# Last stage of a four-stage image network: values by one 1x1 matmul and nine taps on other engines, projection copies on ScalarE

### What does this kernel compute?

```python
def _L3_conv_ref(x, w_hidden, b_hidden, w_dw, b_dw, w_out, b_out):
    PS = 8
    hidden = _conv(x, w_hidden) + b_hidden[None, :, None, None]          # 1x1, 32 -> 192 channels
    dw = _conv(hidden, w_dw, groups=w_dw.shape[0], padding='SAME') + b_dw[None, :, None, None]   # 3x3 depthwise
    q, k, v = jnp.split(dw, 3, axis=1)                                   # 64 channels each
    q_fft = jnp.fft.rfft2(q_patch)                                       # 8x8 patches
    k_fft = jnp.fft.rfft2(k_patch)
    out = jnp.fft.irfft2(q_fft * k_fft, s=(PS, PS))
    output = v * out
    output = _conv(output, w_out) + b_out[None, :, None, None]           # 1x1, 64 -> 32 channels
    return output
...
x = x + _L3_conv_ref(_gn(x), ...)
```

### Which lines change?

The values no longer come from the combined product. TensorE only applies the 1x1 convolution, from `xp`, for two images at a time: `hidden(s, u)` is one matmul of 480 columns (five rows of 96) with weights `wv` of 128x128, four to a strip, into `hps`. ScalarE adds the hidden bias and writes it into `hv`, a strip of ten rows with borders. This runs two strips ahead of the strip that uses it. The 3x3 depthwise part is nine taps over `hv`:
- image pair 0, on VectorE: one `tensor_scalar` (tap 0 and the bias), then eight `scalar_tensor_tensor` that add a scaled shifted `hv` to `vsb`, 768 elements each (`taps`);
- image pair 1: ScalarE scales the shifted `hv` (`scale`, nine instructions of 768 elements; the first writes `vsb`, the others one of two buffers `part`), and GpSimd adds `part` to `vsb` (`sums`, eight instructions). `scale` t waits for sum t-2, since there are two buffers.

The taps run one strip ahead. `take` moves from VectorE to ScalarE. The output bias goes into `residual`, which becomes a `scalar_tensor_tensor`, and L2000 goes. Before the first strip, 8 `hidden` matmuls and all nine taps of strip 0 are done in the new block, on all four engines. The transfers of `xs` stay as they are; they now wait for the last `project` of the strip before the last, not for its last `values`. `stage_norm` loads two more small constants. The weights `wk` shrink from 192 to 128 columns.

```diff
+            def _(pool):
+                def sums(s, i):
+                    for t in range(1, TAPS):
+                        wait(pool, scaled, s, TAPS, t + 1)
+                        wait(pool, summed, s, TAPS - 1, t - 1)
+                        nc.gpsimd.tensor_tensor(vsb[i][:, 1, :], vsb[i][:, 1, :], part[t % 2][:, :], ALU.add).then_inc(summed, 1)
 ...
             def _(act):
+                def take(s, j):
+                    m = j % 2
+                    wait(act, qk_done, s, NPP, j + 1)
+                    wait(act, spec_done, s, NPP, j - 1)
+                    nc.scalar.copy(qk[m][:, :, :].rearrange("p b n -> p (b n)"), qps[m][:, :]).then_inc(qk_sb, 1)
 ...
+                    wait(act, hidden_done, s, 4, u + 1)
+                    if u == 0:
+                        wait(act, tapped, s, TAPS, -TAPS)
+                        wait(act, scaled, s, TAPS, -TAPS)
 ...
+                    nc.scalar.activation(hv[i][:, a, 5 * h + first:5 * h + rows, 1:W + 1],
+                                         hps[:, first * W:rows * W].rearrange("p (r c) -> p r c", c=W),
+                                         ACT.Identity, bias=tap[:, TAPS + 1:TAPS + 2]).then_inc(hidden_sb, 1)
 ...
+                        if t == 0:
+                            wait(act, hidden_sb, s, 4, 4)
+                            wait(act, vo_done, s, NPP, -NPP)
 ...
+                        else:
+                            wait(act, summed, s, TAPS - 1, t - 2)
+                            nc.scalar.activation(part[t % 2][:, :].rearrange("p (r c) -> p r c", c=W), at, ACT.Copy, scale=tap[:, t:t + 1]).then_inc(scaled, 1)
 
                 def body(s, i, n, first, last):
-                    values(s, 0)
-                    values(s, 1)
-                    for j in range(NPP):
-                        spectra(s, j)
-                        if j == 4:
-                            values(s, 2)
-                            values(s, 3)
+                    take(s, 0)
+                    take(s, 1)
+                    hidden(s + 2, i, 0)
+                    spectra(s, 0)
+                    for j in range(2, NPP):
+                        take(s, j)
+                        scale(s + 1, 1 - i, ((), (), (0, 1), (2, 3), (4, 5), (6, 7))[j])
+                        spectra(s, j - 1)
+                        if j == 3:
+                            hidden(s + 2, i, 1)
+                    hidden(s + 2, i, 2)
+                    spectra(s, NPP - 1)
+                    scale(s + 1, 1 - i, (8,))
+                    hidden(s + 2, i, 3)
+                for s in range(2):
+                    for u in range(4):
+                        hidden(s, s, u)
+                    if s == 0:
+                        scale(0, 0, range(TAPS))
                 strips(act, body)
 ...
             def _(dve):
 ...
+                        if t == 0:
+                            nc.vector.tensor_scalar(to, at, tap[:, 0:1], tap[:, TAPS:TAPS + 1], ALU.mult, ALU.add).then_inc(tapped, 1)
+                        else:
+                            nc.vector.scalar_tensor_tensor(to, at, tap[:, t:t + 1], to, ALU.mult, ALU.add).then_inc(tapped, 1)
 ...
                 def body(s, i, n, first, last):
-                    take(s, 0)
                     if not first:
-                        weigh(s + (-1), NPP - 1)
+                        weigh(s + (-1), 1 - i, NPP - 1)
                         residual(s + (-1), 0)
-                    take(s, 1)
+                    taps(s + 1, 1 - i, (0,))
                     if not first:
                         residual(s + (-1), 1)
-                    for j in range(NPP):
+                    taps(s + 1, 1 - i, (1,))
+                    multiply(s, 0)
+                    for j in range(1, NPP):
+                        taps(s + 1, 1 - i, ((), (2,), (3, 4), (5,), (6, 7), (8,))[j])
                         multiply(s, j)
-                        if j + 2 < NPP:
-                            take(s, j + 2)
-                        if j >= 1:
-                            weigh(s, j - 1)
+                        weigh(s, i, j - 1)
 ...
             def _(pe):
-                def values(s, i, v, then=None):
-                    h, a = v // 2, v % 2
-                    wait(pe, v_sb, s, 4, v)
-                    for b in range(2):
-                        for dy in range(3):
 ...
+                def hidden(s, u, then=None):
+                    a, h = u % 2, u // 2
+                    if then is not None:
+                        may_forward(s + (-2), then)
+                    if not there(s):
+                        return
+                    wait(pe, hidden_sb, s, 4, u)
+                    nc.tensor.matmul(hps[:, 0:5 * W], wv[:, a, :], xp[:, ds(s * TR + 5 * h, 5), 1:W + 1], start=True, stop=True).then_inc(hidden_done, 1)
 ...
+                for s in range(2):
+                    for u in range(4):
+                        hidden(s, u)
                 pe.wait_ge(wk_ready, 2)
                 strips(pe, body)
```

131 lines of the change are left out of this document (86 added, 45 removed).

### What does the profiler show before the change?

One profiled execution on the slowest core, in us unless ns is written; L12 is line 12 of the kernel. 1 busy time (PEld: TensorE's weight loads), 2 busy tenths in 40 slices (PEclk: granted clock), 3 DMA queues, 4 the chain that ended last, 5 costly groups with the idle time before them and its releaser, 6 DMA issues. The chain is left out here.

```text
span 2115.6 us, 60272 instructions
## 1 busy us (share of the span) xinstructions
PE 1883.8 (89%) x22133; PEld 1312.7 (62%) x22133; DVE 1280.4 (61%) x2688; ACT 1129.5 (53%) x3617; POOL 737.5 (35%) x671
## 2 busy tenths in 40 slices
PE   5699999999999998279999999768757999999999
PEld 3566666666666666045556655467735777777776
DVE  5178888888888888356788888652462222222222
ACT  2378888888888887266777778400121111111111
POOL 0078787887878876122323333000000000000000
PEclk9889999999999999578999999955778999999999
DMA  4401000000000000565676665250002211121110
GB/s 166 135 19 29 27 28 23 27 28 26 25 26 27 26 25 16 141 164 159 185 186 190 185 191 160 52 98 5 16 15 58 65 46 36 36 62 47 36 36 16
DMA packets 164175, 150.05 MB, mean 71 GB/s; under 512 B 60070, under 2 KB 151340, under 8 KB 163935
## 3 DMA queue, kind: packets, MB, share of 16 engines
q1 hardware_dynamic: 164014, 147.88, 26.3%
HBM read 83.18 MB, written 45.89 MB: 61 GB/s over the span
## 5 line engine op out<-in xcount | busy, mean ns | idle before, releaser
L412 ACT ACTIVATE at_probs<-at_sc,at_nmx 128x196 f32<-128x196 f32 x1152 | 473.8, 424 | 114.1 <-DVE at_nmx L358 114.0
L340 POOL TENSOR_TENSOR at_probs<-at_probs,at_rs 128x784 f32<-128x784 f32 x288 | 430.5, 1495 | 152.6 <-DVE at_rs L363 152.5
L358 DVE TENSOR_REDUCE at_nmx<-at_sc 128x4 f32<-128x784 f32 x288 | 277.7, 964 | 122.3 <-PE at_sc L436 122.3
L447 PE MATMUL at_pt<-at_ident,at_probs 128*98 128x128 f32 x2304 | 311.3, 278 | 40.7 <-DVE at_pts L368 40.1
L447 PEld LDWEIGHTS at_pt<-at_ident,at_probs 128*98 128x98 f32 x2304 | 241.0, 128 | 141.5 <-POOL at_probs L340 78.9
L436 PE MATMUL at_sc<-at_kw,at_qw 32*128 32x196 f32 x2304 | 272.1, 355 | 12.0 <-POOL at_qw L329 8.0
L1247 ACT ACTIVATE dn_mix<-dn_mps 128x432 f32<-128x432 f32 x384 | 182.4, 528 | 119.6 <-PE dn_mps L1142 116.3
L2022 PE MATMUL fc_qps<-fc_wk,fc_xs 99*128 99x128 f32 x1728 | 211.0, 279 | 31.3 <-DMA fc_xs<-in_ones 31.3
L412 ACT ACTIVATION_READ_ACCUMULATOR at_probs<-at_sc,at_nmx 128x1 f32 x1152 | 235.3, 204 | 0.0
L2022 PEld LDWEIGHTS fc_qps<-fc_wk,fc_xs 99*128 99x128 f32 x1728 | 202.1, 194 | 42.0 <-issue 39.1
L436 PEld LDWEIGHTS at_sc<-at_kw,at_qw 32*128 32x128 f32 x2304 | 184.3, 187 | 65.3 <-issue 54.8
(11 more groups left out here) (154 smaller groups left out, 2309.3 us busy)
## 6 DMA issues: line engine op xcount, KB each, us to landing
fc_xs<-fc_xp SPq DMA_DIRECT2D x144, 120.0 KB
dn_slab<-near_image SPq DMA_DIRECT2D x72, 200.0 KB, 4.3
at_vs<-attention_values SPq DMA_DIRECT2D x288, 49.0 KB
dn_offs<-near_maps SPq DMA_DIRECT2D x24, 486.0 KB
near_corners<-dn_split SPq DMA_DIRECT2D x24, 486.0 KB
dn_stack<-near_corners SPq DMA_DIRECT2D x24, 486.0 KB
dn_patch<-near_pixels SPq DMA_DIRECT2D x24, 384.0 KB
attention_values<-ap_vrow SPq DMA_DIRECT2D x21, 256.0 KB, 2.3
```

The source lines that it names most:

```text
L340: nc.gpsimd.tensor_tensor(probs[s][p][:, :, :, :], probs[s][p][:, :, :, :], rs[s][:, 2 * p:2 * p + 2, :].unsqueeze(3).broadcast_to([P, 2, ...
L358: nc.vector.tensor_reduce(nmx[s][:, 2 * p:2 * p + 2, :], sc[p][:, :, 0:2 * NK].rearrange("p b (j k) -> p b j k", j=2), AX.X, ALU.max, nega ...
L412: nc.scalar.activation(probs[s][p][:, b, j, :], sc[p][:, b, NK * j:NK * j + NK], ACT.Exp, bias=nmx[s][:, 2 * p + b, j:j + 1], accum_out=su ...
L447: mm = nc.tensor.transpose(pt[b % 2][0:HK, o:o + P], probs[s][p][:, b % 2, j, HK * c:HK * c + HK], ident[:, :])
```

### What were the times without the change?

| | |
|---|---|
| median of 3 runs | 2129.96 us (2107.49 to 2134.09) |
| span of the profiled execution | 2115.6 us |
| last stage's block, from its first transfer to the end of its last VectorE instruction | 1586.9 to 2112.8 us of the span |
| PE busy | 1883.8 us (89%) |
| PEld busy | 1312.7 us (62%) |
| DVE busy | 1280.4 us (61%) |
| ACT busy | 1129.5 us (53%) |
| POOL busy | 737.5 us (35%) |
| `project`, L2022, the whole kernel | 211.0 us of matmuls x1728 |

### What happened to the run time?

The kernel now needs 2.9% less time.

| | before | changed |
|---|---|---|
| median of 5 runs each | 2118.69 us (2099.91 to 2134.09) | 2056.2 us (2046.17 to 2090.64) |
| ratio, with 95% interval | | 0.9707 [0.9638, 0.9776] |
| profiled execution, span | 2115.6 us | 2088.8 us |
| start of the last stage in it (first transfer) | 1586.89 us | 1603.45 us |
| last stage, first transfer to the end of its last VectorE instruction | 525.9 us | 482.6 us |

The change is faster by 2.9%. The ratio leaves out slow runs, those more than 1.5% above the fastest of their kernel, and the profiled execution of the changed kernel (2090.64 us) is one of them.

A forecast was written before the change was run, and what follows sets the result against it. TensorE was taken to bound the last stage. From the 2115.6 us span: less 79.8 for strips, plus 18.0 for the start and 15.5 for turn-taking, 2069.3; plus 14.4 gives 2084 us, range 2056 to 2120.

The forecast's parts named there:

- A: Rival: VectorE taps and GpSimd sums run side by side without holding each other up; 2068 us, chance 0.33.
- what lies below A: Outcomes faster than the side-by-side rival's 2068 us; chance 0.04.
- B: The forecast itself: VectorE and GpSimd take turns, a sum about 1.66 us, turn-taking costing 15.5 us; 2084 us, chance 0.45.
- The step from the stage to the median: Whole kernel: the median of runs lies 14.4 us above the profiled span, added to 2069.3 to give 2084.
- The start: Before the first project: hidden chain, scalings and sums take 30.1 us, 36 with turn-taking, against 12.1 before.
- The wait for spectra(4): TensorE behind back(3), once a strip: waits about 1.6 us as ScalarE has take(5) and two scalings first.
- A strip without the low clock: Strips 0 to 9: 42.41 less four values (11.12), plus four hidden (3.60) and a 1.6 wait: 36.5 us.
- The wait for a product: Ahead of back(4): with turn-taking TensorE waits 0.85 us more for multiply(4) in each of 11 strips, 9.4 us.
- The clock: TensorE's clock in the last stage: 1.00 from some 5 us behind the first project; no loss priced for pauses.
- a sign of being wrong: Conditions refuting the prediction, among them a sum of 2 us or more, or pauses lowering TensorE's clock.
- C: Rival: the VectorE and GpSimd chain of sums and taps becomes the bound; 2100 to 2150 and above, chance 0.18 with approaches.
- D: Rival: late sums delay scalings, take and spectra in every group, enlarging the 1.6 us wait; no chance of its own.

The follow-up runs named there:

- spectra_first: Changed kernel with ScalarE's copy to `spec` ahead of its group's two scalings; stage 461.9 us, median 2059.33 us, ratio to before 0.9711.
- take_dve: Changed kernel with the projection copies (`take`) back on VectorE; stage 456.1 us, median 2042.31 us, ratio to before 0.972.
- tiny_sums: Changed kernel with GpSimd's sums cut from 768 to 8 elements, all waits kept; stage 465.4 us, whole kernel not timed.
- the control: The changed kernel run again with nothing changed, to see whether stage times repeat; stage 481.5 us against 482.6 before.

### Why was the prediction right or wrong?

**Direction and range: right.** 2056.2 us lies in 2056 to 2120, 0.2 us above its low end. That it lies inside is luck: the terms named for that end (A's 2068.2, less 4 for hidden, less 11 x 0.6 for the wait) give 2057.6, and the terms that moved the time there are not those. Faster by more than 2% was the likeliest class; the chances as listed (A, what lies below A, and B less 0.2) add up to 0.62 and not to the 0.56 that I gave it.

**The stage: right within 3 us.** From B's terms, 525.9 - 79.8 + 18.0 + 15.5 = 479.6; the two profiles show 482.6 and 481.5.

**The step from the stage to the median: wrong.** I made the sum against one profiled execution and added 2129.96 - 2115.6 = 14.4 for what lies around the span, as if it were fixed. In the changed kernel the profiled execution itself took 2090.64 us with a span of 2088.8: 1.8 us lie around it. The rest of the 14.4 was the wandering of the first three stages. In the profiles that part ends at 1586.9 and 1565.5 us in the kernel before, and anywhere from 1558.9 to 1603.5 in the others. The median of 5 came out 28 us below 2084 although the stage was 2 to 3 us longer than B's. Against a before of 2118.69 the stage alone accounts for 43 to 44 of the 62 us; I can't show the rest to be more than this noise, and the profiles show none of it in the last stage.

**The start: right in total, its terms within 1.4 us.** B's 36, measured 36.3 and 36.3; the terms' errors offset each other. The four cold chunks took 1614.14 - 1603.45 = 10.7 rather than 9.8. From the start of the first scaling to that of the last it was 1631.02 - 1614.17 = 16.9 us where the sum had 1.8 + 10.4 + 6.1 = 18.3. The last scaling and the last three chunks took 1639.77 - 1631.02 = 8.8, not 8.1.

**The wait for spectra(4): right.** 1.6 forecast, 1.49 measured, once a strip (1.22 in the first and the last that have it). Its condition was tested by spectra_first and take_dve: it goes to 0.4 us.

**A strip without the low clock: right.** 42.4 - 11.12 + 3.60 + 1.49 = 36.4, and 36.4 was measured. With the pause at 0.35 it is 35.2, as in take_dve. The four values and the hidden chunks of 0.90 hold.

**The wait for a product, 0.85 us in each of 11 strips: wrong in the loop.** Turn-taking is real, but product(4) came 1784.43 - 1777.91 = 6.5 us behind the end of project(5), not 7.2, and TensorE asked for it at 6.6. The terms mis-sized were the step of a sum and a tap, 2.48 rather than 1.66 + 1.02 = 2.68, though a sum alone takes longer than I had priced it (1.87 against 1.66): 0.43 us of a pair overlaps, which I had not thought of between my two bounds. The 1.66 was an estimate from two rows; another row of the kernel before (GpSimd L1296, 1152 elements in float32, 2647 ns) gives with the 600 ns of 196 elements an estimate of 1.82. The wait was hidden by a hair: in spectra_first, with the pause gone, 0.3 us of it shows in each strip, and where no hidden chunk stands ahead of back(4), in strip 10 of the changed kernel, TensorE waits 2.46 us. So the 9.4 us of the sum became 8.0, at another place: 16.7 less 8.7 for the start, and 1.4 of the 8.0 come from the clock: tiny_sums had one low-clock strip fewer than the mean of the two profiles.

**The clock: missing from the sum.** I had named pauses that lower the clock only as a sign of being wrong, and priced them at nothing. The sign came. They cost 1.4 us in seven of ten strips, 10 us, and in five of ten, 7 us, in the control. This stood in for the 9.4 us of waits that didn't come, so that the strip of 37.4 us that I forecast for B was measured as 37.8, or as 36.4, for another reason. A part of the agreement of the total is luck.

**Rivals.** A (side by side) fell by the pair of sum and tap, 2.49 us. C did not come, though a sum took 1.87 us alone and 2.09 in the kernel, over the 2 us that the prediction had named as a sign of being wrong. At a step of 2.48 its formula makes 19.8 + 2.8 + 14.6 = 37.2 us, and strips of 36.4, in take_dve of 35.2, were measured with all eight sums. So the formula is too high by 2 us or more; which of its terms, I can't say. With strict turns of 1.87 + 1.02 it would give 8 x 2.89 + 17.4 = 40.5. D did not come.

### What carries over to other kernels?

Work moved off the bounding engine is free only as to its amount; its place in the other engine's list is not. Here two instructions ahead of one copy made a pause of 1.5 us out of one of 0.4, and exchanging them gave back 20 of 482 us, some 8 of them through the clock. Ask too what the instructions ahead wait for themselves: the scalings were late because a copy ahead of them waited. Before sharing elementwise work between VectorE and GpSimd, price the pair, not the parts: a tap beside a sum took 2.49 us, two taps on VectorE alone 2.10, and 18 taps on VectorE did no worse in the loop than nine and nine and 6 us better at the ends. Judge such a change by the stage in which it lies, when the rest of the program varies by more than the change is worth.
